# Adding a matrix to its transpose in PSUM, with products by the identity

## The diff under test

The block transposes become ordinary products with the identity that are added up in the bank. For row tile j, one product with the identity puts A's row tile itself into bank j; the products of earlier tiles' blocks that belong in bank j follow, and then tile j's own blocks go to banks 0 to j. Each bank then holds A + A^T. GpSimd's addition is gone, and the join waits for the blend instead.

```diff
-            def add_a(b):
-                for t in range(NT):
-                    gp.wait_ge(sm("masked"), NT * b + t + 1)
-                    gp.wait_ge(sm("blended"), NT * b + t + 1)
-                    gp.tensor_tensor(x1[b % 2][:, t, :], x1[b % 2][:, t, :], A[:, t, :], ALU.add).then_inc(sm("a_added"), 1)
...
                         sigmoid(b)
-                        add_a(b)
                         normed(b)
...
                     dve.wait_ge(sm("a_turned"), NT * b + t + 1)
-                    dve.wait_ge(sm("a_added"), NT * b + t + 1)
+                    dve.wait_ge(sm("blended"), NT * b + t + 1)
                     dve.tensor_tensor(x1[b % 2][:, t, :], bank(t), x1[b % 2][:, t, :], ALU.add).then_inc(sm("joined"), 1)
...
             def turn_a(b):
                 for j in range(NT):
                     pe.wait_ge(sm("masked"), NT * b + j + 1)
-                    for t in range(NT):
-                        ins = pe.transpose(bank(t)[:, j * P:(j + 1) * P], A[:, j, t * P:(t + 1) * P], ident[:])
+                    pe.matmul(bank(j), ident[:], A[:, j, :], start=True, stop=False)
+                    for i in range(j):
+                        pe.matmul(bank(j)[:, i * P:(i + 1) * P], A[:, i, j * P:(j + 1) * P], ident[:], start=False, stop=False)
+                    for t in range(j + 1):
+                        ins = pe.matmul(bank(t)[:, j * P:(j + 1) * P], A[:, j, t * P:(t + 1) * P], ident[:], start=False, stop=(j == NT - 1))
                         if j == NT - 1:
                             ins.then_inc(sm("a_turned"), 1)
```

## The program it belongs to

```python
topk_vals = jax.lax.top_k(sim, k)[0]
sparse_mask = (sim >= topk_vals[:, :, -1:]).astype(sim.dtype)
A_learned = jax.nn.sigmoid(sim) * sparse_mask
A_learned = (A_learned + jnp.swapaxes(A_learned, -1, -2)) * 0.5
x = x + (1.0 - gamma) * layernorm(x) + gamma * A_learned
# then z = layernorm(x), the input of the shared and routed experts
```

## The kernel as it stood

| what | value |
|---|---|
| median of 3 runs | 659.68 us |
| profiled execution, its time and its span | 660.73 us, 659.0 us |
| busy share: TensorE, VectorE, GpSimd, ScalarE | 85%, 51%, 40%, 35% |
| four additions of `add_a` in the first batch | 6.3 us, from 49.90 us |
| four masks of the first batch | 4.77 us, from 49.06 us |
| granted TensorE clock, 48 to 54 us (first batch) | 0.50 |

### Its profile

One profiled execution on the slowest core, in us unless ns is written; L12 is line 12 of the kernel. 1 busy time (PEld: TensorE's weight loads), 2 busy tenths in 40 slices (PEclk: granted clock), 3 DMA queues, 4 the chain that ended last, 5 costly groups with the idle time before them and its releaser, 6 DMA issues.

```text
span 659.0 us, 9428 instructions
## 1 busy us (share of the span) xinstructions
PE 562.4 (85%) x2707; PEld 308.8 (47%) x2708; DVE 336.8 (51%) x748; ACT 228.6 (35%) x470; POOL 263.2 (40%) x370
## 2 busy tenths in 40 slices
PE   6602896697997999799969899999999999999990
PEld 2601542243443444334435456656656566566550
DVE  1787683945588677975996322222322323223220
ACT  1770293592742356234631121211212212112110
POOL 2277230740536451651531334444434444444332
PEclk9855899797996999888969999999999999999996
DMA  8980005022000310023050544443443434435333
GB/s 299 373 330 0 1 16 196 0 97 96 16 1 1 131 61 1 0 90 127 1 175 1 156 125 80 70 86 67 79 81 66 81 76 70 90 64 80 65 39 41
DMA packets 31115, 56.45 MB, mean 86 GB/s; under 512 B 2280, under 2 KB 12776, under 8 KB 31088
## 3 DMA queue, kind: packets, MB, share of 16 engines
q0 software_dynamic: 8736, 20.45, 17.9%
q1 hardware_dynamic: 20240, 34.62, 14.8%
q10 hardware_dynamic: 2112, 1.05, 0.5%
HBM read 37.24 MB, written 18.87 MB: 85 GB/s over the span
## 4 chain that ended last, share of the span: by engine, by line
PE 60%; DVE 18%; ACT 8%; DMA 4%; issue 3%; POOL 1%; DVEq 0%; POOLq 0%; SPq 0%; ACTq 0%
PE ps L1292 21%; PE ps L1309 14%; PE ps L1213 7%; PE ps L1224 7%; ACT w_sb L594 3%; PE ps L1236 2%; DVE junk L739 2%; PE ps L1158 2%; DVE room L818 2%; PE ps L1301 2%; DMA z_rows<-room 2%; DVE room L758 2%; DMA out<-room,ridx 1%; ACT ps L565 1%; DVE top L776 1%
## 5 line engine op out<-in xcount | busy, mean ns | idle before, releaser
L1292 PE MATMUL ps<-w_sb,room 128*128 x936 | 146.0, 312 | 2.7 <-DVE room L1027 2.7
L1292 PEld LDWEIGHTS ps<-w_sb,room 128*128 128x128 f16 x936 | 91.2, 98 | 68.8 <-issue 24.6
L1213 PE MATMUL ps<-arena 128*128 128x512 f16 x528 | 116.9, 383 | 0.3 <-DVE wnorm L843 0.3
L1309 PE MATMUL ps<-arena,room 128*128 (+1 forms) x234 | 106.8, 593 | 0.0
L1224 PE MATMUL ps<-sw_sb,arena 128*128 128x512 f32 x192 | 98.8, 661 | 9.2 <-DVE arena L890 9.2
L658 ACT ACTIVATE room<-ps,scl 128x352 f32<-128x352 f32 x39 | 21.6, 555 | 212.4 <-PE ps L1292 212.4
L1110 DVE SCALAR_TENSOR_TENSOR room<-ps,scl,room 128x352 f32<-128x352 f32 x39 | 22.8, 584 | 132.4 <-ACT room L658 132.4
L493 POOL DMA_INDIRECT out<-room,ridx x39 | 62.5, 1602 | 62.4 <-DVE room L1119 60.8
L1213 PEld LDWEIGHTS ps<-arena 128*128 128x128 f16 x528 | 51.8, 99 | 64.6 <-issue 4.0
L1224 PEld LDWEIGHTS ps<-sw_sb,arena 128*128 128x128 f32 x192 | 37.3, 208 | 64.8 <-issue 52.4
L480 POOL DMA_INDIRECT room<-z_rows,gidx x39 | 40.9, 1047 | 59.9 <-PE ps L1236 57.3
(11 more groups left out here) (201 smaller groups left out, 740.5 us busy)
## 6 DMA issues: line engine op xcount, KB each, us to landing
w_sb<-in_L_ffn_w SPq DMA_DIRECT2D x16, 704.0 KB, 7.2
arena<-in_x SPq DMA_DIRECT2D x4, 1024.0 KB, 8.7
z_rows<-room SPq DMA_DIRECT2D x4, 1024.0 KB, 4.5
out<-arena SPq DMA_DIRECT2D x4, 1024.0 KB, 5.0
arena<-in_L_ffn_w SPq DMA_DIRECT2D x8, 512.0 KB, 4.9
w_sb<-in_L_ffn_sw SPq DMA_DIRECT2D x2, 1408.0 KB, 8.7
arena<-in_L_ffn_w SPq DMA_DIRECT2D x8, 192.0 KB, 5.3
sw_sb<-in_L_ffn_sw SPq DMA_DIRECT2D x1, 1280.0 KB, 16.2
```

The lines of the kernel that those rows point to most:

```text
L1213: ins = pe.matmul(bank(HG0 + 2 * (c % 2) + a), w, zT[b % 2][:, hz, k, :], start=(k == 0 and hw == hz), stop=(k == KC - 1 and hw == 1))
L1292: ins = pe.matmul(bank(EH + 2 * par + a)[:, 0:FI], zgT[par][:, hz, k, :], w13_v[:, bass.ds(e + E * a, 1), k, hw, :].rearrange("p a i -> p ...
L1309: ins = pe.matmul(bank(EY + par), hgT[par][0:m, c, :], w2_v[0:m, bass.ds(e, 1), c, :].rearrange("p a n -> p (a n)"), start=(c == 0), stop= ...
```

## A guess before measuring

The prediction took the join, delayed by TensorE's added products, to bound each batch; +5.5 us (first), +0.3 (second) and +4.5 each (third, fourth) summed to 14.8 us, giving 674 us, range 666 to 681.

## Timing with the edit

The kernel now needs 1.6% more time.

The changed kernel takes 669.64 us (median of four runs, 667.57 to 671.85) against 659.32 us; the ratio is 1.016, with a 95% interval of 1.0117 to 1.0202. It is slower by 10.3 us; the interval leaves open whether that is more than 2%. One of the four runs of the kernel before took 911.16 us and does not count in the ratio. The profiled execution took 671.85 us, span 669.8 us, the longest of the four.

The account below looks back on a forecast made before the run.

Parts of the forecast that it names:

- What bounds the kernel there: Where a batch's masks end and TensorE takes over: what delays the join delays the batch; TensorE, not the masks, ends last.
- The masks: Slowed beside GpSimd's additions, the four masks (4.77 us, against 0.75 each alone) should end about 1.7 us sooner.
- The size of the products: Four products of 512 columns at 0.91 us and sixteen block products at 0.23: 7.4 us at full clock, 14.7 at half.
- The half clock in the turning: Before the joins, TensorE has half clock for some 7 us: first batch +5.5 us, third and fourth +4.5 each.
- the sum of the turning: Half clock for some 7 us, full after: first join 10.2 us after TensorE's start, against 4.6, so 5.6 us later.
- The term for the fourth batch: Later join in the fourth batch: +4.5 us, as in the third, as the clock may stay up in one.
- The second batch: Only +0.3 us for the second batch's later join, as ScalarE's squares bind there.
- the hand-over of z: The layer norm behind the join hands z over just as TensorE asks for it; no size given.
- slower by over 2%: Outcome given chance 0.55, against 0.43 for within 2% and 0.02 for faster by over 2%.
- a clock that stays full: Denser work keeps TensorE's clock full: join only 2.1 us later in three batches, next products undisturbed, time about 665 us.

## Review

### Why the prediction was right about the loss, and where its parts were wrong

The main cause is the work that moved onto TensorE where TensorE is the engine that VectorE waits for. Put back to transposes, with GpSimd's addition still gone, the kernel took 658.2 us (ratio 0.9986, 0.9964 to 1.0008); with the products it takes 669.6 (1.016). Without the added products there is no loss. How it divides between their number and the clock is shown in part only.

- **What bounds the kernel there.** The prediction said that a later join delays the batch and that TensorE, not the masks, would end last. The trace agrees: VectorE now idles 5.67 us in the third batch until a bank is ready.
- **The masks.** They were to end about 1.7 us sooner once GpSimd no longer adds beside them; they took 2.74 us instead of 4.77. The Trainium skill, SBUF — State Buffer, "Who interferes with whom", says that a VectorE instruction with two inputs in SBUF contends with a GpSimd instruction that reads SBUF; the fall from 4.77 to 2.74 us agrees. It brought nothing, as the mask had stopped being the last to end. Even with the transposes put back, where it could count, the timed runs show no gain beyond their interval.
- **The size of the products.** The prediction had 7.4 us at full clock, from 0.91 us for a product of a whole row tile (512 columns) and 0.23 for one of a 128 x 128 block, and a join 2.1 us later wherever the clock stayed up. In the fourth batch the clock was 1.00 and the join came 2.0 us later (7.6 against 5.6). The Trainium skill, FP8 and Floating Point Precision, "TensorE Precision Notes", gives four passes through the array for a true f32 product. The trace shows its cost as two instructions for a product of 512 columns, about 1.02 us from start to end at full clock and 0.86 us to the start of the next; it does not show the passes themselves.
- **The half clock in the turning.** The prediction took half clock for some 7 us in the first, third and perhaps fourth batch, and so +5.5, +4.5 and +4.5 us. The first join came 5.1 us later, near to it. In the third batch the clock was 0.72 from 206 to 212 us and 1.00 after, so its join came 3.7 us later, not the 5.6 that the sum of the turning had. In the fourth it never fell: 2.0 us. The term for the fourth batch was the one most oversized: with 1.6 us won back before the experts, as the products behind the turning took 12.2 us at full clock instead of 15.7 us that began at half clock, it cost 0.4 us net, not 4.5.
- **The second batch.** The prediction gave it +0.3 us, because ScalarE's squares of the expert weights bind there; the chain of work that ended last does run through them, from about 130 to 153 us. Its join, too, came 2.0 us later, and none of that reached the third batch. About 2 us of the first batch's delay were even taken up between the first join and the third batch's first mask (from join to second mask 70.8 us instead of 72.2, from there to the third mask 74.6 instead of 75.3). On the chain of work that ended last, the store of the z rows in the first of these stretches takes 9.67 us instead of 11.63; whether that took up the delay was not tested.
- **What the prediction missed.** It took the hand-over of z as fixed: TensorE would arrive as z did. In truth the added products brought the clock back early, so the shared expert's 26 instructions behind them took 12.2 us instead of 14.6, and TensorE then stood waiting 2.1 us for z. Behind that wait the clock was 0.57, and the stretch to the next mask grew from 64.0 to 67.4 us. With that wait filled by products that nobody reads, the stretch was 63.8 us at a clock of 1.00. The Trainium skill, TensorE: Matmul & The Clock Gate, "HAM oscillation — how this bites in real kernels", tells of a kernel whose TensorE drops to half clock in waits between bursts of products; the clock of 0.57 behind the wait and of 1.00 without it agree.

So 674 us with a range of 666 to 681 held the measured 669.6, from a sum of 14.8 us where 10.3 were measured. The median lies within 2%, though the interval ends just above it and slower by over 2% had been given the larger chance. Too much was put on the fourth batch and on the clock in the turning, too little on the clock behind it. That the sum came as near as it did is in part luck: in the profile the third batch cost 7.2 us (3.7 at the join, 3.5 behind it) where 4.5 were put, and the fourth 0.4 where 4.5 were put.

The prediction named one way to a time of about 665: a clock that stays full. With products that nobody reads put into TensorE's waits, both ahead of the turning and for z, the clock was 1.00 from the third batch's masks to the next batch's products, and the kernel took 666.6 us. With only the wait for z filled, in the same series of runs, it took 670.3. The clock therefore carries part of the loss, some 3 us by the medians (669.6 for the change, timed in another series, to 666.6), and the added instructions at full clock the larger part: about 2 us in each of the first, third and fourth batch is what its timeline shows.

What stays open is how the loss divides between the wide products and the block products. With the products of whole row tiles and block transposes the kernel took 671.3 us, with the block products alone 667.1, so that each kind alone showed most of the loss or all of it; each also moved the stretches of half clock (behind the wait for z the clock was 0.50 and 0.69). Nor was the kernel before run with the same fillings, so it isn't known what a clock kept up would bring there.

### What to carry to other kernels

An addition that TensorE makes in a bank has its price in TensorE's instructions (here, in f32, a product with the identity is two where a transpose is one), and that price counts where TensorE is the engine that the next step waits for. Taking work from an engine that ends just in time (here GpSimd, 0.1 us before the last join) need not gain anything: here it gained nothing that the timed runs show, though that work had visibly slowed its neighbour. And when a stretch of TensorE's work gets faster or denser, look for the wait that this opens behind it, as the clock that falls there can cost as much as was won (here 2.4 us in the products, and then 3.5 us behind the wait).

### What was not expected of the hardware

- Neither filling alone measurably shortened the time (669.8 us with products ahead of the turning, 670.3 with products in the wait for z, against 669.6); both together did (666.6). With the first alone, the clock still fell behind the wait for z (0.78 from 222 to 229 us); with the second alone, the first and third joins came 10.2 and 9.1 us after the first mask, as late as without it (10.4 and 9.1).
- A wait of 2.1 us for z was followed by half clock in the changed kernel (0.57 from 229 to 238 us), but the wait of 2.0 us ahead of the fourth batch's turning was not (1.00 from 282 to 290 us):

```profile
282.75 1.13 PE L1172 MATMUL ps<-room,ident 128*128 128x512 f32 x2 [1.97 <-DVE room L811]
```

```profile
282.00:290.00 8.00, 7.25 (x41) 5.22 (x41) 3.99 (x7) 0.49 (x1) 0.15 (x1) 1.00 0.00 0
```

In the kernel before, the same wait ahead of the fourth batch's turning, with transposes and short waits behind it in place of products, was followed by half clock:

```profile
272.31 1.32 PE L1180 MATMUL ps<-ident,room 128*128 128x128 f32 x8 [1.97 <-DVE room L818]
```

```profile
274.00:284.00 10.00, 8.79 (x16) 3.98 (x17) 9.83 (x16) 0.00 (x0) 5.91 (x5) 0.51 0.00 0
```

Behind the wait for z stand transposes too. Whether it is the kind of work behind a wait that decides, these runs do not show.

- Runs of one and the same kernel differ by more here than the 3.6 us that one wait's filling gave in its stretch: 667.57 to 671.85 us for the change, 663.68 to 669.63 with both fillings.
